# Routing of the second and third batch of tokens in a fused attention and expert kernel: rows staged in one piece, scatters placed elsewhere, other PSUM banks

### What does this kernel compute?

```python
h = layernorm(x) * (1 + ca) + sa
# attention layer: token mix, recurrence over time, group norm, gate
h = rms_norm(h, ln1_w);  r, k, v, g, decay = projections(h, shifted h)
def step(S, inps):
    rt, kt, vt, dt = inps
    kv = kt[..., :, None] * vt[..., None, :]
    o = einsum('bhk,bhkv->bhv', rt, S + u[None, :, :, None] * kv)
    return dt[..., None] * S + kv, o
a = h + (groupnorm(o) * g) @ Wo
a = a + gelu(rms_norm(a, ln2_w) @ ffn_w1) @ ffn_w2
x = x + ga * a
# experts
h = layernorm(x) * (1 + cb) + sb
scores = softmax(h @ Wg.T);  topk_val, topk_idx = top_k(scores, 2);  topk_val /= topk_val.sum() + EPS
for e in range(8):
    a, b = split(h @ W1[e].T + b1[e])
    out += ((a * sigmoid(b)) @ Wo.T + bo) * comb[..., e]
x = x + gb * out
```

### Which lines change?

The rows of the second batch (`r == LISTED - 2`) are staged by three transfers into `batch_rows`, which lies in the first nine tiles' place in `h_all`, once those are no longer needed; its eight pairs of scatters stand at other spots of GpSimd's order. The twelve scatters of the third batch (`r == LISTED - 1`) stand at spot 3 instead of spot 7. The third batch's counts go to the bank `decay` and its ranks to `ps_o` instead of `ps_m`, with its steps `code`, `select` and `whole_rows` further up in VectorE's order. The last tile's turned `h2` goes to the bank `key` instead of `ps_k2`. The raw expert weights are loaded into a buffer of their own over the mixing weights, and the bias spread is issued in iteration 21 instead of behind the pipeline. Semaphore names, the buffer declarations that follow from this and the copies that only take the other bank are left out of the diff below.

```diff
         shares = sb("shares", [P, 2, NMIX])
+        with nc.sbuf_tensor("raw_w", [P, 2, E // 2, NT], F32) as raw_w:
+            pass
         mix_hi, mix_lo = sb("mix_hi", [P, 2, NMIX, P], F32R), sb("mix_lo", [P, 2, NMIX, P], F32R)
+        hnT_hi, hnT_lo = ([sb(f"{n}{i}", [P, 1 + NT], F32R) for i in range(2)] for n in ("hnT_hi", "hnT_lo"))
+        assert 4 * NMIX * P + 4 * (1 + NT) >= E * NT
...
         stage = [sb(f"stage{i}", [P, 2, ROW]) for i in range(2)]
+        STAGED = -(-RG * ROW // NT)
+        batch_rows = h_all[:, 0:STAGED].rearrange("p t q d -> p (t q d)")[:, 0:RG * ROW].rearrange("p (g c) -> p g c", c=ROW)
...
-        split_banks = ps_f + [ps_o, key, decay, ps_k2]
+        split_banks = ps_f + [key, decay, ps_k2, ps_o]
...
-        ROWS_AT, EXPERTS_AT = TILES + 5, TILES + 3
+        ROWS_AT, EXPERTS_AT, SPREAD_AT = TILES + 4, TILES + 3, TILES + 5
...
             return step + (Tagger.STEPS if r == BATCHES - 1 and step > Router.SHARED else 0)
+        def totals_bank(r):
+            return decay if r == LISTED - 1 else ps_m
+        def ranks_bank(r):
+            return ps_o if r == LISTED - 1 else ps_m
+        def h2_bank(t):
+            return key if t == LAST else ps_k2
...
                 sp.wait_ge(s["b1_stored"], 32)
-                sp.wait_ge(s["expert_ps"], E)
+                sp.wait_ge(s["red_odd"], TILES)
...
                     stage_pair(r, 1)
+                    stage_batch(r)
...
-                if r < LISTED - 1:
+                if r < LISTED - 2:
...
+            def stage_batch(r):
+                if r == LISTED - 2:
+                    for p in range(2):
+                        sp.wait_ge(s["h3_stored"][p], 16 * BATCH // 2 * (r + 1))
+                    sp.wait_ge(s["x2_ready"], STAGED)
+                    sp.dma_start(batch_rows[:, :, 0:P], pay_groups[:, r * RG:(r + 1) * RG, :]).then_inc(s["batch_staged"], 16)
+                    for i in range(BATCH // TPB):
+                        sp.dma_start(batch_rows[:, i * TPB * NQ:(i + 1) * TPB * NQ, GATE:TAGS],
+                                     mods_dram[r * BATCH // TPB + i, GB:GB + 1, :].unsqueeze(0).broadcast_to([P, TPB * NQ, P])).then_inc(s["batch_staged"], 16)
...
-            run_pipeline(step, {CLEAR_AT: store_blank, BIAS_AT + 1: store_bias, ROWS_AT: load_last_rows})
-            spread_bias()
+            run_pipeline(step, {CLEAR_AT: store_blank, BIAS_AT + 1: store_bias, ROWS_AT: load_last_rows, SPREAD_AT: spread_bias})
...
                 k = m % 2
-                if r < LISTED - 1:
+                if r < LISTED - 2:
                     pool.wait_ge(s["staged"][k], 48 * (r * RG // 4 + m // 2 + 1))
+                    pool.wait_ge(s["route_step"], (r + 1) * Router.STEPS)
+                if r == LISTED - 2 and m == 0:
+                    pool.wait_ge(s["batch_staged"], 16 * (1 + BATCH // TPB))
+                    pool.wait_ge(s["tags_kept"], 1)
...
                     if r < LISTED - 1:
-                        pool.indirect_dma_start(sorted_dram, bass.IndirectOffsetOnAxis(ap=dest[:, g:g + 1], axis=0), stage[k][:, n % 2, :], None).then_inc(s["listed"][k], 16)
+                        row = stage[k][:, n % 2, :] if r < LISTED - 2 else batch_rows[:, n, :]
+                        pool.indirect_dma_start(sorted_dram, bass.IndirectOffsetOnAxis(ap=dest[:, g:g + 1], axis=0), row, None).then_inc(s["listed"][k], 16)
...
                     list_pair(r, spot // 2 - 1)
-                if r == LISTED - 2 and spot % 2 == 1 and spot <= RG - 1:
-                    list_pair(r, spot // 2 - 1)
-                if r == LISTED - 2 and spot == RG + 3:
-                    list_pair(r, RG // 2 - 1)
-                if r == LISTED - 1 and spot == 7:
+                if r == LISTED - 2:
+                    for m in {6: (0, 1), 7: (2,), 10: (3, 4), 11: (5,), 14: (6,), 15: (7,)}.get(spot, ()):
+                        list_pair(r, m)
+                if r == LISTED - 1 and spot == 3:
...
                         tagger.tag(batch_tags(pool, r))
+                    if r == LISTED - 2:
+                        pool.wait_ge(s["x2_ready"], STAGED)
+                        pool.wait_ge(s["tag_step"], (r + 1) * Tagger.STEPS)
+                        pool.tensor_copy(batch_rows[:, :, TAGS:], tags[:, r * RG:(r + 1) * RG, :]).then_inc(s["tags_kept"], 1)
...
                     after(act, s["h2T_ps"], t)
-                    act.activation(h2T_hi[:], ps_k2[:], ACT.Copy).then_inc(s["h2T_ready"], 1)
+                    act.activation(h2T_hi[:], h2_bank(t)[:], ACT.Copy).then_inc(s["h2T_ready"], 1)
...
                 w_dram = ins["L0_ffn_W1"].rearrange("e (p c) d -> p e (c d)", c=CH)
-                act.wait_ge(s["red_odd"], TILES)
+                act.wait_ge(s["k_ps"], TILES)
+                act.wait_ge(s["g_ps"], TILES)
...
                 for i in range(2):
-                    act.dma_start(rs_prod[:, i], w_dram[:, i * E // 2:(i + 1) * E // 2]).then_inc(s["expert_in"], 16)
+                    act.dma_start(raw_w[:, i], w_dram[:, i * E // 2:(i + 1) * E // 2]).then_inc(s["expert_in"], 16)
...
                 act.wait_ge(s["y_ready"], TILES)
+                for k in range(2):
+                    act.wait_ge(s["listed"][k], 16 * RG * (LISTED - 1) // 2)
...
+            def count_classes(r):
+                pe.wait_ge(s["route_step"], r * Router.STEPS + Router.CHOSEN)
+                pe.matmul(totals_bank(r)[:, 0:RG * CLASSES], ones[:], sel[:].rearrange("p g e -> p (g e)"), start=True, stop=True).then_inc(s["totals_ps"], 1)
+            def rank_tokens(r):
+                pe.matmul(ranks_bank(r)[:, 0:RG * CLASSES], below[:], sel[:].rearrange("p g e -> p (g e)"), start=True, stop=False)
+            def add_offsets(r):
+                pe.wait_ge(s["route_step"], r * Router.STEPS + step_of(r, Router.OFFSET))
+                pe.matmul(ranks_bank(r)[:, 0:RG * CLASSES], ident[:], off[:, :, 0:RG].rearrange("p e g -> p g e"), start=False, stop=True).then_inc(s["ranks_ps"], 1)
...
                 for r in batch(2):
-                    pe.wait_ge(s["route_step"], r * Router.STEPS + step_of(r, Router.OFFSET))
-                    pe.matmul(ps_m[:, 0:RG * CLASSES], ident[:], off[:, :, 0:RG].rearrange("p e g -> p g e"), start=False, stop=True).then_inc(s["ranks_ps"], 1)
+                    if r != LISTED - 1:
+                        add_offsets(r)
...
                     for r in batch(2):
-                        pe.wait_ge(s["route_step"], r * Router.STEPS + Router.PLACED)
+                        if r != LISTED - 1:
+                            pe.wait_ge(s["route_step"], r * Router.STEPS + Router.PLACED)
...
                     after(pe, s["h2_ready"], t)
-                    after(pe, s["y_ready"], t - 1)
-                    turn(ps_k2, h2, s["h2T_ps"])
+                    if t == LAST:
+                        pe.wait_ge(s["kv_ready"], TILES * DK)
+                        pe.wait_ge(s["ruk_ready"], TILES)
+                    else:
+                        after(pe, s["y_ready"], t - 1)
+                    turn(h2_bank(t), h2, s["h2T_ps"])
+                for r in batch(1):
+                    if r == LISTED - 1:
+                        pe.wait_ge(s["scan_ready"], TILES * DK)
+                        pe.wait_ge(s["o_ready"], TILES)
+                        count_classes(r)
+                        rank_tokens(r)
...
                 for r in batch(1):
-                    pe.wait_ge(s["logits_ready"], min((r + 1) * BATCH + 1, TILES))
-                    pe.wait_ge(s["route_step"], r * Router.STEPS + Router.CHOSEN)
-                    pe.matmul(ps_m[:, 0:RG * CLASSES], ones[:], sel[:].rearrange("p g e -> p (g e)"), start=True, stop=True).then_inc(s["totals_ps"], 1)
+                    if r != LISTED - 1:
+                        pe.wait_ge(s["logits_ready"], min((r + 1) * BATCH + 1, TILES))
+                        count_classes(r)
...
                     for r in batch(1):
-                        pe.wait_ge(s["totals_ready"], r + 1)
+                        if r != LISTED - 1:
+                            pe.wait_ge(s["totals_ready"], r + 1)
...
                     after(pe, s["h2lo_ready"], t)
+                    after(pe, s["y_ready"], t - 1)
...
                     mixed(ps_f[0], MIX_V, p, s["v_ps"])
+                for r in batch(1):
+                    if r == LISTED - 1:
+                        add_offsets(r)
...
                 for r in batch(1):
-                    pe.wait_ge(s["totals_ready"], r + 1)
-                    after(pe, s["gelu_ready"][3], min(r * BATCH + ROUTE_LAG - 4, LAST))
-                    pe.matmul(ps_m[:, 0:RG * CLASSES], below[:], sel[:].rearrange("p g e -> p (g e)"), start=True, stop=False)
+                    if r != LISTED - 1:
+                        pe.wait_ge(s["totals_ready"], r + 1)
+                        after(pe, s["gelu_ready"][3], min(r * BATCH + ROUTE_LAG - 4, LAST))
+                        rank_tokens(r)
...
                 for e in range(first, end):
```

(31 more changed lines are left out.)

### Where does the old version spend its time?

One profiled execution on the slowest core, in us unless ns is written; L12 is line 12 of the kernel. 1 busy time (PEld: TensorE's weight loads), 2 busy tenths in 40 slices (PEclk: granted clock), 3 DMA queues, 4 the chain that ended last, 5 costly groups with the idle time before them and its releaser, 6 DMA issues. The chain is left out here.

```text
span 730.8 us, 14276 instructions
## 1 busy us (share of the span) xinstructions
PE 620.9 (85%) x3527; PEld 473.8 (65%) x3527; DVE 600.9 (82%) x1378; ACT 517.3 (71%) x1309; POOL 538.4 (74%) x662
## 2 busy tenths in 40 slices
PE   2556889999999899987997979544999999999994
PEld 0433557677777657655765766423788888888884
DVE  6389999999999999988999455732888888888884
ACT  2656678889888787878576575710477888888883
POOL 5467668899999879999879863776366666666666
PEclk8799999999999999999898897758899999999998
DMA  4999888989889979878879496767244444444530
GB/s 107 259 137 134 115 135 129 135 149 142 162 140 145 147 125 148 155 150 168 133 153 176 110 242 169 203 190 235 45 81 82 76 78 79 81 80 83 86 69 2
DMA packets 106052, 95.60 MB, mean 131 GB/s; under 512 B 16379, under 2 KB 84566, under 8 KB 105846
## 3 DMA queue, kind: packets, MB, share of 16 engines
q1 hardware_dynamic: 87446, 77.62, 57.6%
q0 software_dynamic: 16176, 12.75, 10.1%
q10 hardware_dynamic: 2352, 4.33, 1.9%
HBM read 36.13 MB, written 25.61 MB: 84 GB/s over the span
## 5 line engine op out<-in xcount | busy, mean ns | idle before, releaser
L1943 POOL DMA_INDIRECT out<-res,index x91 | 141.4, 1553 | 78.9 <-DVE res L2013 62.2
L792 POOL TENSOR_TENSOR rs_prod<-rT,state_rows 128x512 f32<-128x512 f32 x128 | 139.5, 1099 | 40.0 <-DVE state_rows L1437 38.6
L1432 DVE TENSOR_TENSOR kv<-key,v_spread 128x512 f32<-128x512 f32 x128 | 84.9, 673 | 10.7 <-DMA v_spread<-vT 8.9
L1437 DVE TENSOR_TENSOR_SCAN state_rows<-decay,state_rows,kv 128x512 f32<-128x512 f32 x64 | 79.8, 1267 | 0.0
L1437 DVE TENSOR_TENSOR_SCAN state_rows<-decay,kv 128x512 f32<-128x512 f32 x64 | 75.8, 1204 | 0.0
L1875 ACT ACTIVATE sig<-ps_a 128x256 f32<-128x256 f32 x91 | 35.1, 385 | 54.6 <-issue 18.4
L1211 PEld LDWEIGHTS ps_k<-w,gel 128*128 128x128 f32 x512 | 62.9, 203 | 16.5 <-issue 14.1
L1211 PE MATMUL ps_k<-w,gel 128*128 128x128 f32 x512 | 65.3, 289 | 1.7 <-ACT gel L1043 1.7
L1980 DVE SCALAR_TENSOR_TENSOR half<-ps_b,xg,sig 128x256 f32<-128x256 f32 x91 | 43.6, 480 | 27.6 <-ACT sig L1879 19.4
L1190 PE MATMUL ps_f<-hnT_hi,mix_hi 128*128 128x512 f32 x128 | 54.9, 429 | 8.6 <-DVE hnT_lo L1552 7.5
L1973 DVE SCALAR_TENSOR_TENSOR ps_a<-ps_a,xg,sig 128x256 f32<-128x256 f32 x91 | 44.4, 487 | 19.4 <-issue 11.4
(11 more groups left out here) (328 smaller groups left out, 1896.9 us busy)
## 6 DMA issues: line engine op xcount, KB each, us to landing
v_spread<-vT SPq DMA_DIRECT2D x128, 256.0 KB, 6.4
xg<-sorted_scratch SPq DMA_DIRECT2D x91, 130.0 KB
xin<-in_L_attn_x SPq DMA_DIRECT2D x16, 256.0 KB, 6.4
x<-in_L_attn_x SPq DMA_DIRECT2D x16, 256.0 KB, 5.1
out<-x SPq DMA_DIRECT2D x16, 256.0 KB
sorted_scratch<-gel SPq DMA_DIRECT2D x4, 910.0 KB, 8.4
tokens_scratch<-h SPq DMA_DIRECT2D x12, 256.0 KB
stage<-tokens_scratch SPq DMA_DIRECT2D x16, 128.0 KB, 5.1
```

What stands on the lines that cost most here:

```text
L792: pool.tensor_tensor(rs_prod[:, p, idx % 4], rT[p][:], state[idx][:, p * NT:(p + 1) * NT], ALU.mult).then_inc(s["rs_ready"], 1)
L1432: dve.tensor_tensor(kv[idx % 2][:], key[:], v_spread[idx % SPREADS][:], ALU.mult).then_inc(s["kv_ready"], 1)
L1437: dve.tensor_tensor_scan(state[idx][:, 1 + p * NT:1 + (p + 1) * NT], decay[:], kv[idx % 2][:], first, ALU.mult, ALU.add) \
L1943: pool.indirect_dma_start(out_rows, bass.IndirectOffsetOnAxis(ap=index[k % RESULTS][:, i:i + 1], axis=0), res[k % RESULTS][:, i, :], None, ...
```

### How long did it take before?

| | |
|---|---|
| median of 3 runs | 738.6 us |
| the profiled execution | 732.6 us |
| its span | 730.8 us |
| PE / PEld busy | 620.9 us (85%) / 473.8 us (65%) |
| DVE busy | 600.9 us (82%) |
| ACT busy | 517.3 us (71%) |
| POOL busy | 538.4 us (74%) |
| DMA | 95.60 MB, mean 131 GB/s |

### What was expected?

The prediction took one long chain, from the last tile's second norm to the last batch's routing and the barrier, to set the end; 2.5 + 0.5 + 0.6 = 3.6 us took 738.6 to 735.0 us, range 731.5 to 738.8.

### Did it help?

The edit cost 0.81% of the run time.

Over 19 runs each the changed kernel took 744.89 us (740.46 to 749.20) and the kernel before 739.31 us (731.75 to 741.68), a ratio of 1.0081 [1.0059, 1.0103]: slower, where a gain was forecast. The profiled executions, 750.49 us after and 732.6 us before, lie further apart than these medians: the first is longer than any of the 19 runs, the second shorter than all but one. They serve to find the place of the loss, and the medians give its size.

The account below looks back on a forecast made before the run.

Parts of the forecast that it names:

- The twelve scatters of the third batch: GpSimd at the hand-over to the expert stage: start about 8 us sooner; taking them away alone gives under 1 us.
- GpSimd's short waits for staged rows: GpSimd's waits of 4.36, 3.28 and 6.06 us vanish with rows staged at once; two norm steps come about 0.5 us earlier.
- The way to slower: Staging burst, six scatters and bias spread hold up x of the last tiles by 6 us: 742 us; slower 0.12.
- The other banks: Last tile's feed-forward products: 1.5 us at the down-projection and about 1 us in front of it, 2.5 us gain.
- the first product: Last tile's first feed-forward product on TensorE: no longer waits for the third batch's counts, starts some 3 us sooner.
- VectorE's scan: The offset product between the products waits for it; it moves up only 0.6 us or so, eating most of 3 us.
- the down-projection: Last tile's second feed-forward product on TensorE: no longer starts behind 0.96 and 1.67 us of ranking, 1.5 us gain.
- The sum: Whole kernel: 2.5 + 0.5 + 0.6 = 3.6 us of gain, from 738.6 to 735.0 us.
- The early bias spread: Bias spread moved forward out of the hand-over to the expert stage: less DMA traffic there, 0.6 us gain.

### Why the forecast of a gain was wrong

**The main cause.** The change made the kernel slower, 744.89 against 739.31 us, because the gate columns of sixteen groups are now fetched in one go by two broadcasts, each of which reads one 512-byte row of DRAM 1,024 times: 2,048 packets, of which only 73 to 89 per us passed. They landed 21.1 and 28.2 us after their issue, GpSimd stood for 13.04 us in front of its first scatter, the statistics of x of tile 13 came 13.9 us later than before, and this delay reached the last routing step almost whole (12.7 us). With only the source address of these columns changed, to rows that differ (a kernel that never fetches the gates, and so shows the cost alone), they landed in 7.0 and 9.6 us, the stall was 0.55 us, and the kernel took 735.47 us, 0.9962 [0.9926, 0.9998] of before. So this one cost is worth about 9 us, more than the whole loss of 5.6 us. That the two profiles are 12.7 us apart in this stretch and the medians only 5.6 us in all comes in part from the profiled executions, which lie further apart than the medians (750.49 and 732.6 us); the rest is not explained.

**The step that failed.** The forecast took away GpSimd's short waits for staged rows (4.36, 3.28 and 6.06 us) and took it that rows staged at once would be there when asked for: in its sum the staging itself stood at nothing. One wait of 13.04 us came in their place. Only its way to a loss named the staging, by its bytes (2 MB) and not by its form. The trace of the kernel before had a sign of it: a transfer of the gates of two groups, 256 packets, landed in 5.9 us (median of 400 to 500 us), its twin with the features, as many bytes, in 4.0 us. Eight such transfers in a row on one queue, at 2.9 to 3.5 us of packets each, are 23 to 28 us. In the trace after, 25 us pass from the landing of the staged features at 412.7 us to the landing of the second gate transfer at 437.4 us.

**The way to slower was named, with too small a chance.** The forecast had as its strongest way to a loss that the burst, the six scatters and the bias spread would hold up x of the last tiles by 6 us, for 742 us (738.6 us and two thirds of 6 us are 742.6 us, with none of the gains taken off). It had the place right: staged rows, six scatters, gating, x, statistics of x (a wait of 10.41 us on VectorE). The delay was 12 to 14 us instead of 6, it came from the wait for the gates and not from bytes or scatters, and anything slower was given 0.12. What it missed is the second thing that such a burst holds up. With the scatters put four spots later the kernel still took 745.55 us, since GpSimd then waited 12.8 us for the residual's reload, which had been issued behind the gates. The six scatters by themselves cost little: with the gates from another address they stood in the same place, statistics of tile 13 came 22.7 us after the last recurrence scan, against 20.3 us before, and the kernel was faster than before. The Trainium skill, "DMA: Bandwidth & Descriptors", section "Queues, rings and completion order", says that each DMA engine takes the descriptors of a ring in their order; the reload that waits behind the gates agrees with it.

**The other banks: 2.5 us forecast, none seen in the time.** With the second batch staged in pairs and the bias spread late, so with the banks, their order, the weights' own buffer and an earlier load of the last rows as all that was left, the kernel took 738.04 us beside 738.04 us, 0.9996 [0.9959, 1.0034]. A gain of 2.5 us would be 0.9966, so it isn't excluded, and the earlier load may have cost some of it. In that trace the stretch from VectorE's step `h` (`h<-h,mods_late`) to its last cast of `dest`, which ends the routing, was 2.0 us shorter than before, while step `h` itself came 5.1 us later after the last scan. The banks alone were not run.

In the whole change part of the forecast step was sound. Counted from VectorE's step `h` (436.36 us before, 454.68 us after), the first product started 3.8 us sooner, where some 3 us were forecast, VectorE's scan ended 1.5 us sooner, where 0.6 us were counted, and the down-projection started after 12.0 us instead of 15.0 us. But the down-projection itself took 5.86 us instead of 3.75 us, which gives 2.1 of the 3.1 us back, and at the last cast 0.4 us were left (43.35 against 42.92 us from the same step).

The granted clock changed sides. Before, it was 0.50 in the first products (444 to 447 us) and 1.00 in the down-projection (451 to 455 us). After, TensorE paused for 1.76 us in the middle of the products, until VectorE's scan was done; the clock was 1.00 ahead of the pause, 0.68 behind it and 0.61 in the down-projection. The sum had the wait for the scan in it, not the clock on its two sides. What sets the level is not shown. Of the seven traces with the new order, four have a pause of 1.74 to 1.81 us there, the fast products ahead of it, and a down-projection of 5.56 to 5.86 us. In the other three the pause is 0, 0.69 and 1.42 us, some or all of the products ahead of it ran slow, and the down-projection took 3.84 us. The two levels are 1.2 and 2.4 GHz; the products with 512 columns start 0.23 us apart at the one (459.17 to 459.40 us) and 0.43 us apart at the other (464.91 to 465.34 us). The Trainium skill, "TensorE: Matmul & The Clock Gate", section "Wait — 56ns, not 53.3ns?", gives 215.7 and 426.7 ns for these; the trace agrees on the slow level and is 0.01 us longer on the fast one.

**The early bias spread: 0.6 us of gain forecast.** Taken out of the hand-over to the expert stage, the spread goes out at 451.53 us, among the last reloads. With staging in pairs this cost 6.2 us (744.21 against 738.04 us with the spread put back), since it stood in front of the last pairs on the queue: GpSimd waited 11.56 us for one, and at most 4.85 us with the spread late. With the rows staged at once there are no pairs left for it to hold. What it costs or gives there alone wasn't run.

**The twelve scatters of the third batch.** That they were nearly off the end was forecast and held: after, the last of them starts at 493.82 us, ahead of VectorE's last cast at 497.60 us; before, it started at 479.74 us, level with the cast at 479.71 us. Against that cast they moved up by 3.8 us, where about 8 us were forecast; nothing hung on it.

**The sum.** With the broadcasts' slowness taken away the whole change took 735.47 us. That this is near the forecast of 735.0 us is no proof of its terms: the 2.5 us for the banks were not seen by themselves, and the removed waits of GpSimd, with 0.5 us in the sum, shortened nothing from tile 14's statistics to tile 15's, 15.1 us before, after and in this run. Of the gain of 2.6 us in that run it is not known how it is split between the staging, the earlier scatters and the early spread; its interval, 0.02% to 0.74%, hardly excludes none.

**What stays open.** The rate of the broadcast may come from the one address that all packets of a transfer read, or from the way in which such a repeating pattern is turned into packets and spread over the engines; the run with another address changes both. It hardly changes the packets' size: 2,880 of its 3,403 packets in the same 12 us lie between 512 bytes and 2 KB. A packet of the broadcast took 25 ns of an engine (14.1% of 16 engines' 12 us over 1,064 packets), so the time was lost between packets and not inside them, as far as this trace counts it. The Trainium skill, "DMA: Bandwidth & Descriptors", section "Why a DMA increments its semaphore by 16 and not by 1", lets the slowest dimension of both sides decide how many engines take part, which for 128 partitions would be all 16. The trace shows 2.3 of 16 busy, but not on which engines the packets ran; a few engines well used, and sixteen of them mostly without a packet, would look alike.

### What carries over to other kernels?

Price a transfer by its packets and by the landing time that the trace has for the same source and form, not by its bytes, and multiply that by the number of pieces before you put them together: a slow short transfer that hides well becomes a wall when sixteen groups' worth stand in a row. Then look at what is issued behind it on the same queue, since moving the reader away helps nothing if the next reload waits in the same line. Where a change puts a wait into the middle of TensorE's products, look at the granted clock of the stretch behind, and don't count the products on either side at the old speed.

### What did the hardware show that was not expected?

- Reading two rows of 512 bytes, each for 128 partitions and 8 groups, moved at 89 packets per us and 45 GB/s with a DMA share of 14.1%, while with the same transfers from other addresses the same 12 us of the kernel saw 3,403 packets and a share of 73.0%, later transfers included. The broadcast's packets took 25 ns of an engine each; they were few, not slow. A low DMA share was here the sign of a blocked queue, not of a free one.
- Cutting it into 4 or 8 transfers gained nothing: GpSimd's waits were 14.8 and 12.5 us, against 13.0 us with two.
- In four traces a pause of 1.74 to 1.81 us amid the products went with a clock that fell from 1.00 to about 0.6, and the 32 products of the down-projection behind it took 5.56 to 5.86 us instead of 3.75 us. In three traces with a shorter pause or none they took 3.84 us, and some or all of the products ahead ran slow instead.
